# Latent attention rebuilt: row maxima from the high halves in two row groups, 1024-key tiles, mask added on VectorE, score pieces in single banks

### What is the reference?

```python
# layer 0, attention: h is the layer-normed and modulated x, 16 heads of 64, latent width 32
q = einsum('bld,dhk->blhk', h, Wq)
latent = einsum('bld,dc->blc', h, Wkv_down)
k = einsum('blc,chk->blhk', latent, Wk_up)
v = einsum('blc,chk->blhk', latent, Wv_up)
attn = einsum('bqhd,bkhd->bhqk', q, k) / sqrt(64)
attn = softmax(where(causal_mask, attn, finfo.min), axis=-1)
y = einsum('bhqk,bkhd->bqhd', attn, v)
x = x + ga * einsum('bqhd,hdo->bqo', y, Wout)
```

### Which lines change?

The fills use only the high half of the query and of the latent (32 rows instead of 96). The high latents are kept twice, in rows 0 to 31 (`lat`) and in rows 64 to 95 (`lat_hi`), so a fill can use either row group. A row block whose keys number more than 512 is one tile over two banks of `stT`, its first 512 keys computed in one row group and the rest in the other; narrower blocks alternate between the groups. The mask is no longer added by a matmul: VectorE adds `maskw` and takes the maximum in one `tensor_tensor_reduce`, which writes the sum back into PSUM. There are 32 such pieces per group of heads, in an order that gives each tile step 1,536 keys in two or three blocks. The transposed scores move to the two single banks `bank`, and each segment has its own activation, 48 per group instead of 24. The fold of two half maxima, the copy `vo_now` and the hardware loops over the steps are gone; the steps are unrolled. The diff, cut to its core:

```diff
--- before.py
+++ after.py
@@ -45,12 +45,27 @@
 SUB = 2 * NTL
 CHUNK_END = {1: 0, 5: 1}
-FILLS = [(j, i, h) for j in range(GR) for i in range(QB) for h in range(1 + (i >= 4))]
-NF = len(FILLS)
-NFH = NF // GR
-
-SHARE = [3, 4, 3, 5, 5, 4, 4, 3, 4, 4, 5, 4]
-assert sum(SHARE) == NF and sum(SHARE[:NTL]) == NF // 2 and len(SHARE) == SUB
+ROW_BLOCKS = [(7, 0, 2), (7, 3), (6, 1, 2), (6, 0, 3), (1, 4, 4), (5, 5)]
+assert sorted(i for step in ROW_BLOCKS for i in step) == [i for i in range(QB) for x in range(2)]
+
+
+def row_units():
+
+    units, share = [], []
+    for pair in range(GR // 2):
+        heads = [2 * pair] * QB
+        for step in ROW_BLOCKS:
+            for i in step:
+                units.append((heads[i], i))
+                heads[i] += 1
+            share.append(len(step))
+    return units, share
+
+
+UNITS_A, SHARE = row_units()
+NU = len(UNITS_A)
+NUH = NU * 2 // GR
+HEAD_FIRST = {j: min(n for n, u in enumerate(UNITS_A) if u[0] == j) for j in range(GR)}
...
-        vo_now = sa("vo_now", [P, D])
+        lat_hi = sa("lat_hi", [3 * C0, T], F16)
+        maskw = sa("maskw", [P, L], BF16)
         lat = sa("lat", [97, T], F16)
...
         row_max = sa("row_max", [P, GR * QB])
...
@@ -238,16 +251,9 @@
         def steps(eng, body):
-            body(0, 0, None, None)
-            body(1, 0, 0, None)
-            with eng.Fori(2, 4) as s:
-                body(s, 0, 0, 0)
-            body(4, 1, 0, 0)
-            body(5, 1, 1, 0)
-            with eng.Fori(6, 8) as s:
-                body(s, 1, 1, 1)
-            body(8, None, 1, 1)
-            body(9, None, None, 1)
+            for s in range(NG + 2):
+                at = [s - d for d in range(3)]
+                body(s, *(g // GR if 0 <= g < NG else None for g in at))
         def norm_count(k, name, v):
...
+
+        def q_bank(n):
+
+            return quad[n] if n < 2 else bank[n % 2][:]
...
@@ -354,20 +365,16 @@
...
-            pool.memset(identb[:], 0.0).then_inc(S["consts"], 1)
+            pool.memset(maskw[:], 0.0).then_inc(S["consts"], 1)
+            pool.wait_ge(S["consts"], 1)
+
+            pool.affine_select(out=maskw[:, L - P:L], in_=maskw[:, L - P:L], compare_op=ALU.is_ge, fill=NEG, base=0,
+                               pattern=[[-1, P]], channel_multiplier=1).then_inc(S["consts"], 1)
...
@@ -538,11 +539,12 @@
                 if n < 2:
                     pe.wait_ge(N["h"], norm_count(0, "h", c + 1))
-                if n in (4, 5):
-                    pe.wait_ge(S["q_lo_ready"], n - 3)
-                elif n > 5:
-                    pe.wait_ge(S["q_staged"], n - 5)
-                mm(quad[n % 4], qk[:, (g % GR) * P:(g % GR + 1) * P],
+                if n == 2:
+                    pe.wait_ge(S["lat_ready"], NC)
+                    pe.wait_ge(S["lat_top"], NC)
+                if n >= 4:
+                    pe.wait_ge(S["q_staged"], n - 3)
...
@@ -562,33 +564,33 @@
             m.then_inc(S["vo_product"], 1)
             def body(s, bm, be, bp):
-                first = isinstance(s, int) and s == 0
-
                 def fill(f):
-                    j, i, half = FILLS[f]
-                    n = NF * s + f
-                    if first and f < 2:
-                        if f == 0:
+                    j, i = UNITS_A[f]
+                    n = NU * s + f
+                    if n < 2:
+                        if n == 0:
                             pe.wait_ge(S["lat_ready"], NC)
-                            pe.wait_ge(S["consts"], 7)
+                            pe.wait_ge(S["lat_top"], NC)
                     else:
                         pe.wait_ge(S["max_taken"], n - 1)
-                    if first and f % NFH == 0:
+                    if s == 0 and f == HEAD_FIRST[j]:
                         pe.wait_ge(q_first[j], 16 * 3)
-                    width = min(CH, (i + 1) * P - half * CH)
-                    diag = (i // 4 == half)
-                    o = bank[f % 2]
-                    m = mm(o[:, 0:width], q_st[0:96, bass.ds(GR * s + j, 1), i * P:(i + 1) * P]
-                           .rearrange("p o t -> p (o t)"),
-                           lat[0:96, bm * L + half * CH:bm * L + half * CH + width], start=True, stop=not diag)
-                    if diag:
-                        m = mm(o[:, width - P:width], identb[:], maskb[:], start=False, stop=True)
+                    width = (i + 1) * P
+                    if width > CH:
+                        parts = ((0, lat, 0, CH), (2 * C0, lat_hi, CH, width))
+                    elif f % 2:
+                        parts = ((2 * C0, lat_hi, 0, width),)
+                    else:
+                        parts = ((0, lat, 0, width),)
+                    for row, keys, k0, k1 in parts:
+                        m = mm(stT[:, n % 2, k0:k1], q_st[row:row + C0, GR * s + j, i * P:(i + 1) * P],
+                               keys[row:row + C0, bm * L + k0:bm * L + k1], start=True, stop=True)
                     m.then_inc(S["scores_ready"], 1)
                 def turn_max(pair, g):
-                    pe.wait_ge(S["row_max_ready"], 2 * g + pair + 1)
-
-                    if not (isinstance(g, int) and g == 0 and pair == 0):
+                    pe.wait_ge(S["max_taken"], NU * g + NUH * (pair + 1))
+
+                    if g > 0 or pair > 0:
                         pe.wait_ge(S["neg_max_ready"], 2 * g + pair)
                     else:
...
-                    if not (isinstance(s, int) and s == 1 and k == 0):
-                        pe.wait_ge(S["exp_done"], 2 * n - 1 + x)
-                    h = GR * (s - 1) + 2 * (k // NTL) + x
-                    for kb, q0, at in segs:
-                        m = mm(stT[:, x, at:at + CH - q0], lat[0:97, be * L + kb * P:be * L + (kb + 1) * P],
-                               q_st[0:97, bass.ds(h, 1), c * CH + q0:(c + 1) * CH].rearrange("p o t -> p (o t)"),
-                               start=True, stop=True)
-                    m.then_inc(S["st_ready"], 1)
+                    kb, q0, at = segs[part]
+                    for x in range(2):
+                        e = 4 * n + 2 * part + x
+                        if e >= 2:
+                            pe.wait_ge(S["exp_done"], e - 1)
+                        h = GR * (s - 1) + 2 * (k // NTL) + x
+                        mm(bank[x][:, 0:CH - q0], lat[0:97, be * L + kb * P:be * L + (kb + 1) * P],
+                           q_st[0:97, h, c * CH + q0:(c + 1) * CH], start=True, stop=True)\
+                            .then_inc(S["st_ready"], 1)
                 def values(k, g, bg, part):
                     n = SUB * g + k
...
-                    if part == 0:
-                        if t in MASKED:
+                    if t in MASKED:
+                        if part == 0:
                             pe.wait_ge(S["masked"], 16 * g + 8 * (k // NTL) + 2 * MASKED[t] + 2)
-                        else:
-                            pe.wait_ge(S["exp_done"], 2 * n + 2)
-                        if segs[0][0] == 0 and not (isinstance(g, int) and g == 0 and k == 0):
-                            v = 4 * g + 2 * (k // NTL) + c
+                    else:
+                        pe.wait_ge(S["exp_done"], 4 * n + 2 * part + 2)
+                    if part == 0 and segs[0][0] == 0:
+                        v = 4 * g + 2 * (k // NTL) + c
+                        if v > 0:
                             pe.wait_ge(S["y_copied"], v)
                     kb, q0, at = segs[part]
...
-                    mm(bankM[:, :], vo_now[:], y_n[:, c, :], start=True, stop=True).then_inc(S["proj_done"], 1)
...
+                    mm(bankM[:, :], vo[:, (s - 2) % GR, :], y_n[:, c, :], start=True, stop=True).then_inc(S["proj_done"], 1)
...
+                at = 0
                 for k in range(SUB if bm is not None or be is not None else 5):
                     before = (k - 1, s - 1, be) if k else (SUB - 1, s - 2, bp)
-                    if k and be is None:
+                    if before[2] is None:
                         before = None
-                    if before and before[2] is None:
-                        before = None
-                    work = []
-                    if be is not None:
-                        work += [(scores_t, k, 0), (scores_t, k, 1)]
-                    for pair, g, there in ((0, s, bm), (1, s - 1, be)):
-                        if there is not None and k == TURN_AT[pair]:
-                            work += [(turn_max, pair, g)]
-                    if before:
-                        work += [(values, *before, 0), (values, *before, 1)]
-                    if first:
-                        work += [(queries, *q) for q in later_q_of(k)]
-                    fl = fills_of(k) if bm is not None else []
-
-                    done = 0
-                    for n, (product, *which) in enumerate(work):
-                        upto = len(fl) * (n + 1) // (len(work) + 1)
-                        for f in fl[done:upto]:
-                            fill(f)
```

(110 more changed lines are left out.)

43 lines of the change are left out of this document (15 added, 28 removed).

### What does the profiler show before the change?

One profiled execution on the slowest core, in us unless ns is written; L12 is line 12 of the kernel. 1 busy time (PEld: TensorE's weight loads), 2 busy tenths in 40 slices (PEclk: granted clock), 3 DMA queues, 4 the chain that ended last, 5 costly groups with the idle time before them and its releaser, 6 DMA issues.

```text
span 803.5 us, 13135 instructions
## 1 busy us (share of the span) xinstructions
PE 712.3 (89%) x4570; PEld 289.9 (36%) x4570; DVE 495.5 (62%) x876; ACT 459.6 (57%) x647; POOL 214.6 (27%) x278
## 2 busy tenths in 40 slices
PE   5997699999999999999997769996798888888996
PEld 4452233333333333333223324552243333333442
DVE  0567366666666666666314565876568558558674
ACT  1552355464646555555664354566676676676674
POOL 4052022121212121222221017730134233223433
PEclk9997799999999999999998797998699999999999
DMA  8038200000000000000002000000000000000000
GB/s 182 9 75 173 59 1 1 2 0 0 1 1 1 1 2 2 1 1 0 1 1 105 1 0 1 1 1 0 2 0 1 0 1 2 0 1 1 10 17 26
DMA packets 11952, 13.79 MB, mean 17 GB/s; under 512 B 3472, under 2 KB 8064, under 8 KB 11520
## 3 DMA queue, kind: packets, MB, share of 16 engines
q1 hardware_dynamic: 11904, 13.16, 6.9%
HBM read 5.75 MB, written 1.05 MB: 8 GB/s over the span
## 4 chain that ended last, share of the span: by engine, by line
PE 69%; DVE 15%; issue 5%; ACT 4%; POOL 2%; SPq 2%; DMA 1%; POOLq 0%; DVEq 0%; ACTq 0%
PE bankY L632 18%; PE bank L581 9%; PE stT L853 7%; PE stT L609 6%; PE bank L877 6%; DVE hid L1563 3%; PE stT L746 2%; DVE part_max L1264 2%; PE stT L545 2%; SPq L327 2%; DVE hidh L1568 2%; POOL hidh L474 2%; PE bank L585 2%; PE stT L502 1%; PE bank L767 1%
## 5 line engine op out<-in xcount | busy, mean ns | idle before, releaser
L1264 DVE TENSOR_REDUCE part_max<-bank 128x1 f32<-128x512 f32 (+3 forms) x384 | 201.3, 554 | 112.3 <-PE bank L585 68.6
L980 ACT ACTIVATE probs<-stT 128x896 f32<-128x896 f32 (+1 forms) x192 | 144.7, 803 | 128.9 <-PE stT L609 128.8
L632 PE MATMUL bankY<-probs,latO 128*32 128x512 f32 (+3 forms) x1536 | 160.7, 497 | 1.4 <-POOL probs L432 0.9
L581 PE MATMUL bank<-lat,q_st 96*128 96x512 f16 (+3 forms) x384 | 127.3, 341 | 11.9 <-DVE part_max L1264 10.7
L474 POOL TENSOR_TENSOR hidh<-hid,hidh 128x1024 f16<-128x1024 f32 x32 | 76.1, 2377 | 187.3 <-ACT hidh L1142 187.3
L1563 DVE TENSOR_TENSOR hid<-bankY,hid 128x1024 f32<-128x1024 f32 x64 | 78.3, 1223 | 67.3 <-PE bankY L864 59.7
L877 PE MATMUL bank<-hidh,w2h 128*128 128x512 f16 x384 | 93.9, 380 | 19.2 <-DVE hidh L1568 10.5
L432 POOL TENSOR_SCALAR_AFFINE_SELECT probs<-probs 128x256 f32<-128x256 f32 x128 | 51.3, 409 | 222.6 <-ACT probs L980 222.6
L609 PE MATMUL stT<-q_st,lat 97*128 (+4 forms) x384 | 93.3, 329 | 8.7 <-DMA q_st<-neg_max 6.7
L853 PE MATMUL stT<-xnh,w1h 128*128 128x512 f16 x384 | 98.0, 394 | 0.0
L581 PEld LDWEIGHTS bank<-lat,q_st 96*128 96x128 f16 (+1 forms) x384 | 37.2, 97 | 162.2 <-DVE part_max L1264 80.7
(11 more groups left out here) (245 smaller groups left out, 791.0 us busy)
## 6 DMA issues: line engine op xcount, KB each, us to landing
q_st<-xc SPq DMA_DIRECT2D x8, 256.0 KB, 5.0
w<-in_w SPq DMA_DIRECT2D x2, 1024.0 KB, 5.9
x_rows<-in_x SPq DMA_DIRECT2D x4, 256.0 KB, 4.5
q_st<-q_hi SPq DMA_DIRECT2D x16, 64.0 KB, 2.0
q_st<-q_hi SPq DMA_DIRECT2D x8, 128.0 KB, 2.4
q_st<-sq SPq DMA_DIRECT2D x4, 256.0 KB, 4.9
out<-x_rows SPq DMA_DIRECT2D x4, 256.0 KB, 2.3
wmod<-in_wmod SPq DMA_DIRECT2D x2, 384.0 KB, 4.7
```

Of the source, the lines that this page charges most:

```text
L581: m = mm(o[:, 0:width], q_st[0:96, bass.ds(GR * s + j, 1), i * P:(i + 1) * P] .rearrange("p o t -> p (o t)"), lat[0:96, bm * L + half * CH ...
L632: m = mm(bankY[r:r + C0, q0:CH], latO[:, bg * QB + kb, o:o + C0], probs[:, k % 2, x, at:at + CH - q0], start=(kb == 0), stop=(kb == 4 * c ...
L980: A(probs[:, k % 2, x, 0:width], stT[:, x, 0:width], ACT.Exp).then_inc(S["exp_done"], 1)
L1264: V.tensor_reduce(part_max[:, half, j, i:i + 1], bank[f % 2][:, 0:width], AX.X, ALU.max)\
```

### How long did it take before?

| | |
|---|---|
| Median of 3 runs | 805.59 us (805.32 to 813.85) |
| Profiled execution, time / span | 805.39 / 803.5 us |
| PE busy | 712.3 us (89%) |
| DVE busy | 495.5 us (62%) |
| ACT busy | 459.6 us (57%) |
| POOL busy | 214.6 us (27%) |
| Granted TensorE clock, mean | 0.951 |

### Faster or slower?

The edit cost 1.3% of the run time.

The changed kernel takes 818.28 us (median of four runs, 817.78 to 839.15); the kernel before takes 805.46 us beside it. The ratio is 1.0134, with a 95% interval of 1.0073 to 1.0194: it is slower by 13 us, where 25 us less was forecast. A few executions ran 8 us or more above the others of their kernel at a lower granted clock; the profiles compared here are of 0.94 to 0.95, save one that is marked.

What follows compares the result with a forecast made beforehand. The prediction took TensorE to bound the attention stage: masks and row groups at 2.1 us each per step save 4.2, 29 us over seven steps, less 4 us given back, for 780 us, range 762 to 808.

Steps and rivals of the forecast that it cites:

- the sum: Interleaved attention steps: masks and row groups save 4.2 us per step, 29 us over seven, with 4 us given back.
- I give back 4 us for tighter hand-offs: Attention steps: 4 us lost as score banks refill only after their exponential and small tiles meet VectorE pieces that no longer shrink.
- The first step and the fill-free last ones stay as they are: Both ends of the attention: the first step, which waits for DMA, and the last ones without fills were to keep their time.
- The two row groups run side by side, 2.1 us per step: Fills of sixteen wide row blocks: no second pass, 2.1 us saved per step; without it only 15 us are left.
- The masks, worth 2.1 us per step,: Fills in the steps: 32 mask matmuls leave TensorE, about 0.065 us each, 2.1 us per step.
- VectorE and ScalarE: Steps: VectorE's pieces take 24.3 us, ScalarE rises from 25 to 29 in a step of 39; neither binds.
- The 24 further activations: ScalarE, per step: 24 more activations at a fixed 0.16 us cost 3.8 us, and it still has room.
- The rival: VectorE's fused add-and-maximum at half rate: steps of 47 to 50 us, kernel about 845 us; slower by over 1% had 0.13.

### Why was the prediction wrong?

**The main cause.** Two costs that the sum did not hold, of about the same size, ate the saving. The first: the transposed scores went from four PSUM banks to two, because the fills took four. With the old fills and masks put back into the changed kernel, it took 850.0 us, a ratio of 1.046 to the kernel before. With four score banks given to that same kernel it took 822.5. Two banks instead of four thus cost about 18.8 us in the seven interleaved steps and 5.6 us in the fill-free step (up to 1.1 and 1.7 us of it by a lower clock), where the sum allowed 4 us in all. The second: each change between a product of 32 rows and one of 97 costs TensorE about 0.1 us, so that the two row groups, for which the sum had 15 us of gain, lost 6.6 us. As an estimate from these differences, with either of the two as forecast (20.4 and 21.6 us less) the kernel would have taken about 797 us and been faster.

The changed kernel's own trace shows the first cost: in the steps TensorE waits 18.7 us for exponentials, where the kernel before has no such wait. The Trainium skill warns of such pressure in "TensorEngine Tiling (Array Packing)", section "Gotcha 1: PSUM Pressure": row tiles write to different banks, so row tiling raises PSUM pressure. The trace agrees in part: the banks were short, but with fills of 96 rows in the same four banks the wait was still 16.4 us, so it is the tiles of 1,024 keys that took the banks, with row groups or without.

**The balance of the steps.** Read as a chain of kernels, the steps take 300.0 us before; 312.4 with the scores in segments but four banks, and the steps unrolled; 331.2 with two banks; 299.9 with the new fills (blocks of up to 1,024 keys, mask on VectorE, their places in the queue) still of 96 rows; and 306.5 with the 32-row fills in two groups. So +12.4, +18.8, -31.3 and +6.6 make the +6.5 measured. The split depends on the order in which the parts are put in, but each difference is one of two traces. The +12.4 is in the main a cost of the mixed kernel, with the new order over the old fills: there TensorE waits 15.4 us for VectorE (5.1 before), and in the changed kernel 0.5. Unrolling was not tried alone; 19.2 of the 20.5 us in which TensorE is idle in the changed kernel's steps are waits for ScalarE and VectorE, which leaves it little.

**"I give back 4 us for tighter hand-offs"** is the first term that failed. The banks alone cost 18.8 us in the steps. The allowance fits a steady run of tiles, in which each exponential ends before its bank is needed. But ScalarE also does logarithms, copies and the inverse of the sums between exponentials, and two banks hold no stock for it. The timeline of the kernel after shows one such burst (ScalarE and TensorE):

```profile
248.60 0.63 ACT L990 ACTIVATE x_rows<-rstd 64x512 f32<-64x512 f32 x1 [0.45 <-DVE rstd L1281]
248.85 1.07 PE L636 MATMUL bankY<-probs,latO 128*32 128x512 f32 x8
...
249.25 0.63 ACT L991 ACTIVATE x_rows<-rstd 64x512 f32<-64x512 f32 x1
249.90 0.63 ACT L996 ACTIVATE inv_sum<-x_rows 128x512 f32<-128x512 f32 x1
250.44 2.15 ACT L980 ACTIVATE probs<-bank 128x512 f32<-128x512 f32 x4
...
251.07 0.88 PE L613 MATMUL bank<-q_st,lat 97*128 97x512 f16 x2 [1.15 <-ACT probs L980]
```

Three activations of 0.63 us hold the exponentials back; both banks are full, and TensorE's next score stands idle for 1.15 us until 251.07, when the first exponential has emptied its bank. All 21 waits that make up the 18.7 us, three in each step, follow such a burst, at the least a logarithm and a copy.

**"The first step and the fill-free last ones stay as they are"** failed by 9.1 us (39.1 to 48.2), the larger part of the net loss. The score part acts where there are no fills as well: scores and values now alternate by segment, and scores wait for their two banks. With four banks and the old order put back in the fill-free step alone, that stretch took 40.1 us. With the segment-wise order but four banks, under the old fills, it took 41.5. So most of the loss here is the banks, with up to 1.7 us of half clock behind a wait for one of them, and about 2 us the order, which has scores and values change places 48 times there instead of 24. The first step stayed nearly as forecast: exponentials begin 3.4 us earlier.

**"The two row groups run side by side, 2.1 us per step"** was right in the mechanism and wrong in the sum. The trace shows them starting 0.01 us apart. But a 32-row fill after a 97-row score costs 0.10 us more of the queue, as the pitches 0.43 and 0.33 us with 32-row and 96-row fills show, and a score after a 32-row fill about 0.09 us more (0.31 against 0.22 for 512 columns). With fills of 96 rows in one group the steps were 6.6 us shorter, not 15 longer. The prediction had no price for the change of shape. Counted in the two traces, the steps hold 569 changes of shape with 32-row fills and 359 with 96-row ones; 210 more at 0.1 us are 21 us, as an estimate, and 21 less the 15 gained are the 6 us lost. With the 32-row fills and the mask on VectorE put into the kernel before, alone and in tiles of 512 keys, it took 824.6 us, ratio 1.019: the masks' saving did not even cover the changes. The Trainium skill has the rule, in "TensorEngine Tiling (Array Packing)", section "Key Properties": "Changing tiling mode (not just tile) drains the TensorE". It gives no time there; this trace agrees, with about 0.1 us.

**The masks, worth 2.1 us per step,** were about right in kind: the new fills without row groups took 31.3 us out of the steps (331.2 to 299.9). That is more than the 15 us of the masks, in part since waits for maxima fell from 10.2 to 0.8 us and those before the turned maxima from 3.9 to none, while waits for exponentials rose from 10.3 to 16.4; the masks were not tried alone.

**VectorE and ScalarE** stay behind TensorE, as said. VectorE's piece is dearer than estimated, since the accumulator is read by an instruction of its own: 192.7 and 36.3 us over eight groups are 28.6 us per step, not 24.3. It does not bind: with the maximum over the last 128 keys only, VectorE did 117 us less and the kernel took 821.4 us, no less, at a clock of 0.940 where the changed kernel's profile has 0.950. The 24 further activations were rightly called harmless: with them alone, in four banks, the kernel took 1.0019 times the time before (0.9965 to 1.0073).

**The rival** named in the prediction, an add-and-maximum at half rate and 845 us, did not occur: 1,024 elements took 1.25 us. The chance of 0.13 for slower by over 1% was put on the wrong mechanism.

### What carries over to other kernels?

Count PSUM banks before moving work between engines: a change that gives one product wider tiles takes them from another, and the loser pays wherever its consumer works in bursts. Look at the stages in which the improved work is absent (here the step without fills), for they pay the price and get nothing. And when products of few rows are interleaved with full ones, price each change of shape from the pitch of the queue: side by side only pays in runs long enough to cover two changes.

### What did the runs show of the hardware?

- A 32-row product behind a 97-row one costs TensorE's queue about 0.10 us (0.43 against 0.33 us for the two scores ahead of it), though both use 128 columns, and the way back about 0.09 us. Products of 96, 97 and 128 rows and 128 columns follow each other without it: a 384-column fill with its mask advanced the queue by 0.23 us. It is the 128 columns that count there: ahead of a value product, of 128 rows and 32 columns, a 512-column fill takes 0.31 us of the queue with 96 rows and 0.32 with 32 (medians of the steps), where ahead of a score the 96-row one takes 0.22 to 0.23.
- The fused add-and-maximum is two instructions: for 1,024 elements 1,249 ns, and 142 ns to read the accumulator. In and out of PSUM it runs at the pace of a plain sum of two tiles (1,223 ns).
- The clock can fall behind short waits, and not each time. Four kernels have two score banks in the fill-free step, and in each TensorE waits about 1.3 us there for an exponential. In three (the changed one, the one with the old fills, the one with 96-row fills) the granted clock then was 0.50 for 3.4 us; in the one with the short maximum it stayed at 1.00, and the stretch took 46.3 us instead of the changed kernel's 48.2. The kernels with four score banks there, whose longest wait before the end is 1.13 us, kept 1.00 until the last products of the attention.
- The full clock does not come back with the work. TensorE is nearly idle at a granted clock of 0.50 while the first step waits for DMA (busy 0.4 of the 5 us from 80 to 85 before). Exponentials begin at 88.1 us before and at 84.7 after, but the clock is full again at 90.5 and 92.3 us, so most of the 3.4 us won at the start was run at half speed.
